# A new order of the engine programs behind the last pair of chunks

## The chip, the cores and the metric

The kernel runs on one core of a Trainium2 chip. The core has five engines with a program each: TensorE (PE in the profile), VectorE (DVE), ScalarE (ACT), GpSimd (POOL) and SyncE (SP, which here only issues DMAs). Each engine works through its own program strictly in the written order and waits on semaphores that the others raise. The metric is the device time of one launch in microseconds, shown as the median of a few runs. Everything is computed in 32-bit floats, but for a few one-hot matrices in bf16.

## The reference

One layer of a network over x, 2048 tokens by 128 features, in two blocks:

1. `x1 = x + attn(layernorm(x))`, where `attn` is a state-space block (Mamba-2 form): its own layer norm, a projection to a gate z, to channels xBC and to step sizes dt, a causal convolution of four taps over xBC with SiLU, a scan over chunks of tokens (within a chunk a masked and decayed product, between chunks a carried state), then `y * silu(z)`, an RMS norm over 256 features, the output projection, and the residual.
2. `x2 = x1 + ffn(layernorm(x1))`, where `ffn` is a mixture of 8 experts with a capacity of 160 tokens each. A token goes to the expert with the largest router logit, `rank` counts how many tokens before it chose the same expert, and if the rank is below 160 the token passes through its expert's MLP (128 to 512 to 128). A token with no place left passes through one shared overflow MLP (`ow1`, `ow2`) in its stead.

The rank of a token depends on all the tokens before it, so the last tokens must be normed, routed and ranked before every place in the experts' buffers is known.

## The kernel before

The 2048 tokens are 16 chunks of 128, worked through in 8 pairs. After a preparation of the whole sequence (norm, projections, convolution, decays), every engine runs a function `pair(i)` for i from 0 to 7. The pairs 3 to 6 are a loop; pair 7 (`PAIRS - 1`, `last` in the code) is written out behind it and then followed by a tail of single calls. Behind the tail comes the expert stage.

A pair works at three depths at once. Pair i computes the scan of chunks 2i and 2i+1; it ends chunk 2i-1 (RMS factor, projection, residual) and the second layer norm of pair i-1; and it routes, ranks and scatters pair i-2. The steps for one chunk c, or for a pair q, and their lines:

- **The scan's end, chunk c.** DVE multiplies y by the gate into `yg` (L1344). ACT squares and sums it (`sum_squares`, L700). POOL makes the RMS factor `rms` from that (`rms_factor`, L498 and L503). PE transposes `yg` (`turn_yg`, L959), ACT copies it out (`take_ygT`, L705), PE projects it (`project`, L968), and DVE adds `rms` times the projection to x (`residual`, L1350).
- **The second norm, pair q.** DVE takes statistics and aggregates them (`ln2_stats` L1355, `ln2_aggregate` L1360). POOL makes factor and shift of them in four small instructions, from `ve` (L508) to `nm` (L516), in `ln2_factor`. ACT applies them to both chunks (`ln2`, L721, into `rowC`; for the last pair L796, into `row_last`).
- **Routing, pair q.** PE transposes the normed rows (`turn_xf`, L975), ACT copies them out as `xfT` (`take_xfT`, L712), PE makes the logits (`router`: a bias product L982, then L985), DVE chooses the expert (`choose`, L1369 to L1379), PE ranks the tokens with a triangular matrix (`rank`, L1017 to L1019), DVE makes slot numbers (`slots`, L1384 to L1398).
- **The overflow MLP, pair q.** PE multiplies `xfT` by four blocks of `wo1` (`hidden`, L995; `hidden_last`, L1005, for the last pair), ACT applies bias and ReLU (L737, L742), PE multiplies by `wo2` in two tiles of 128 tokens (`overflow_tile`, L1026), DVE mixes the result into the output rows (`finish`, L1403 and L1411), SP stores them (`store_pair`, L345).
- **The scatter, pair q.** ACT copies the normed rows to `rowS` (`keep_rows`, L730), which waits until all scatters before it have landed. POOL raises the token numbers (L528) and starts two indirect DMAs, one for each chunk of the pair (L534; for the last pair L575), that write the rows to their slots in device memory.

Behind the last pair's scatter, SP reads all the slots back (L378), once every scatter has landed. The expert stage transposes them (L1098) and runs the eight experts' products (L1112, L1126) and transposes (L1136) on PE. POOL adds the results to the stored output by ten indirect DMAs (L586). These wait for the stores of all pairs.

In the tail, some waits tie the order of one engine to another. `router(6)` on PE writes to PSUM bank 5, where the overflow product of pair 5 lies, and waits until `finish(5)` has read it (`ov_read`). `rank(6)` shares bank 6 with the hidden blocks and waits until ACT has read three of them. `hidden(6, 2)` and `hidden(6, 3)` wait until ACT has read the block two before in the same bank. `keep_rows(6)` waits for the landing of both DMAs of `scatter(5)`, as does the last instruction of `slots(6)`.

Names count from 0: `NT - 1` is chunk 15, `PAIRS - 1` is pair 7, `PAIRS - 2` is pair 6, and `PAIRS - 3` is pair 5.

Of the kernel before, what the change touches and what calls it, by code (L numbers as in the profile page):

```python
# [75 lines left out]
def build(nc, x, sheet, in_w, out_w, router_w, ow1, ow2, w1, w2, out):  # L76
    with ExitStack() as ctx:
# [308 lines left out]
        def _(pool):  # L386
# [118 lines left out]
            def ln2_factor(q):  # L505

                pool.wait_ge(mv2_ready, 2 * q + 2)
                pool.tensor_tensor(ve2[:, :], mv2[:, :, 1], eps[:, 0:2], ALU.add).then_inc(ve2_ready, 1)  # L508
                pool.tensor_tensor(nmean[:, :], mv2[:, :, 0], minus[:, :], ALU.mult).then_inc(ve2_ready, 1)
                pool.wait_ge(ve2_ready, 2 * q + 2)  # L510
                if begun(q):

                    pool.wait_ge(xf_ready, 2 * q)
                pool.tensor_tensor(rs2[:, :], ve2[:, :], mhalf[:, 0:2], ALU.pow).then_inc(rs2_ready, 1)  # L514
                pool.wait_ge(rs2_ready, q + 1)
                pool.tensor_tensor(nm2[:, :], nmean[:, :], rs2[:, :], ALU.mult).then_inc(nm2_ready, 1)  # L516

            def pass_waits():

                pool.tensor_tensor(passed[:, :], eps_sum[:, :], eps_sum[:, :], ALU.add).then_inc(passes, 1)  # L520

            def scatter(q):


                pool.wait_ge(rowS_ready, q + 1)
                pool.wait_ge(tok_ready, q + 1)
                tok_c = rowS[:, :, D:ROW].bitcast(I32)
                pool.tensor_tensor(tok_c, tok_c, pair_step[:, :].unsqueeze(2), ALU.add).then_inc(tok_ready, 1)  # L528
                pool.wait_ge(tok_ready, q + 2)
                pool.wait_ge(slot_ready, q + 1)  # L530
                pool.wait_ge(filled, 16)
                pass_waits()
                for j in range(2):
                    pool.indirect_dma_start(slots_dram, bass.IndirectOffsetOnAxis(ap=sloti[:, j:j + 1], axis=0),  # L534
                                            rowS[:, j, :], None, bounds_check=SLOTS - 1, oob_is_err=False).then_inc(scattered, 16)

            weighted(0, 0)
            weighted(1, 1)
# [26 lines left out]
                pair(i)  # L565
            pair(PAIRS - 1)
            rms_factor(NT - 1, 1)
            scatter(PAIRS - 3)
            ln2_factor(PAIRS - 1)
            scatter(PAIRS - 2)  # L570

            pool.wait_ge(xf_ready, 2 * PAIRS)
# [19 lines left out]
        def _(act):  # L592
# [80 lines left out]
            def chunk_decay(c, k, i):  # L673

                act.wait_ge(csb_in[k], 16 * i + 16)
                if begun(c - 1):

                    act.wait_ge(m_ready, c - 1)
                for h in range(H):
                    last = act.activation(decay[:, k, h * P:(h + 1) * P], csb[:, k, h * P:(h + 1) * P], ACT.Exp,  # L680
                                          bias=ncs_all[:, bass.ds(c * H + h, 1)])
                last.then_inc(decay_ready, 1)
# [68 lines left out]
            def pair(i):  # L751
                last = isinstance(i, int) and i >= PAIRS - 1

                if begun(i):
                    take_ygT(2 * i - 1, 1)
                    sum_squares(2 * i - 1, 1)
                if begun(i - 1):
                    take_xfT(i - 2)
                scale_off(2 * i + 1, 1)
                if begun(i - 1):  # L760
                    hidden(i - 2, 0)
                    hidden(i - 2, 1)
                if not last:
                    chunk_decay(2 * i + 2, 0, i + 1)
                if isinstance(i, int) and i < 2:
                    for g in LATE_Z[i]:
                        gate(g)

                sum_squares(2 * i, 0)
                take_ygT(2 * i, 0)  # L770
                if begun(i - 1):
                    hidden(i - 2, 2)
                    hidden(i - 2, 3)
                if not last:
                    scale_off(2 * i + 2, 0)
                if begun(i - 1):
                    keep_rows(i - 2)
                if not last:
                    chunk_decay(2 * i + 3, 1, i + 1)
                if begun(i):  # L780
                    ln2(i - 1)

# [2 lines left out]
            with act.Fori(3, PAIRS - 1) as i:  # L785
                pair(i)
            pair(PAIRS - 1)
            sum_squares(NT - 1, 1)
            take_ygT(NT - 1, 1)
            take_xfT(PAIRS - 2)  # L790
            for b in range(FB - 1):
                hidden(PAIRS - 2, b)

            act.wait_ge(nm2_ready, PAIRS)
            for j in range(2):
                act.activation(row_last[:, j, 0:D], x_all[:, 2 * (PAIRS - 1) + j, :], ACT.Identity,  # L796
                               bias=nm2[:, j:j + 1], scale=rs2[:, j:j + 1]).then_inc(xf_ready, 1)
            keep_rows(PAIRS - 2)
            hidden(PAIRS - 2, FB - 1)
            take_xfT(PAIRS - 1, 3)  # L800
            for b in range(FB):
                hidden_last(b)
# [34 lines left out]
        def _(pe):  # L837
# [158 lines left out]

            def hidden_last(b):

                if b != 1:

                    pe.wait_ge(hid_ready, (PAIRS - 1) * FB + (b - 1 if b else 0))
                else:

                    pe.wait_ge(rank_step, 2 * PAIRS - 1)
                pe.matmul(bank[7 - b % 2][:, 0:2 * P], wo1[:, b * P:(b + 1) * P], xfT[:, :], start=True, stop=True).then_inc(hid_done, 1)  # L1005
# [30 lines left out]
            def pair(i):  # L1036
                last = isinstance(i, int) and i >= PAIRS - 1

                front(2 * i + 1, 1, i)
                if begun(i):  # L1040
                    turn_yg(2 * i - 1, 1)
                diag(2 * i, 0)
                if isinstance(i, int) and i < 2:
                    for g in LATE_Z[i]:
                        z_proj(g)
                if begun(i - 1):
                    turn_xf(i - 2)
                if begun(i):
                    project(2 * i - 1, 1)
                if begun(i - 1):  # L1050
                    router(i - 2)
                    hidden(i - 2, 0)
                    hidden(i - 2, 1)

                if not last:
                    front(2 * i + 2, 0, i + 1)
                turn_yg(2 * i, 0)
                diag(2 * i + 1, 1)
                if begun(i - 1):
                    hidden(i - 2, 2)  # L1060
                    hidden(i - 2, 3)
                project(2 * i, 0)
                if begun(i - 1):
                    rank(i - 2)
                    overflow(i - 2)

# [2 lines left out]
            with pe.Fori(3, PAIRS - 1) as i:  # L1069
                pair(i)  # L1070
            pair(PAIRS - 1)
            turn_yg(NT - 1, 1)
            turn_xf(PAIRS - 2)
            project(NT - 1, 1)
            router(PAIRS - 2)
            for b in range(FB):
                hidden(PAIRS - 2, b)
            rank(PAIRS - 2)

            turn_xf(PAIRS - 1, row_last, 3)  # L1080
            router(PAIRS - 1, 1)
            hidden_last(0)
            rank(PAIRS - 1, 0)

            pe.wait_ge(ov_read, PAIRS - 2)
            overflow_tile(PAIRS - 2, 0, bank[5], hT)
            for b in range(1, FB):
                hidden_last(b)
            overflow_tile(PAIRS - 2, 1, bank[5], hT).then_inc(ov_done, 1)
            pe.wait_ge(hid_ready, PAIRS * FB - 2)  # L1090
            overflow(PAIRS - 1, bank[4], hT_last)

# [68 lines left out]
        def _(dve):  # L1161
# [260 lines left out]
            def pair(i):  # L1422
                last = isinstance(i, int) and i >= PAIRS - 1

                scores(2 * i + 1, 1)
                carry_state(2 * i + 1)
                summed(2 * i, 0)
                mix(2 * i + 1, 1)
                gate_y(2 * i, 0)
                if begun(i):  # L1430
                    residual(2 * i - 1, 1)
                    ln2_stats(i - 1)
                if begun(i - 1):
                    choose(i - 2)

                if last:
                    dve.wait_ge(st2_ready, 2 * (i - 1) + 2)
                    dve.wait_ge(nm2_ready, i - 1)
                    ln2_aggregate(i - 1)
                else:  # L1440
                    scores(2 * i + 2, 0)
                    carry_state(2 * i + 2, i - 1 if begun(i) else None)
                    if begun(i):
                        ln2_aggregate(i - 1)
                summed(2 * i + 1, 1)
                if not last:
                    mix(2 * i + 2, 0)
                gate_y(2 * i + 1, 1)
                residual(2 * i, 0)
                if begun(i - 1):  # L1450
                    slots(i - 2)
                if begun(i - 1):
                    finish(i - 2)

            pair(0)
# [12 lines left out]
            dve.wait_ge(st2_ready, 2 * q + 2)  # L1468
            dve.wait_ge(nm2_ready, q)
            ln2_aggregate(q)  # L1470
            choose(q - 1)
            slots(q - 1)
            choose(q, 1)
# [61 lines left out]
```

## Time and profile before

| | |
|---|---|
| runs | 211.29, 214.27 and 214.48 us; median 214.27 us |
| the profiled execution | 211.06 us, of which the span from its first to its last instruction is 209.0 us |
| PE (matmul) | busy 162.4 us, 78% of the span |
| DVE | busy 142.2 us, 68% |
| POOL | busy 137.1 us, 66% |
| ACT | busy 120.8 us, 58% |
| PE's granted clock, mean | 0.901 of full speed |

All times in the trace count from the first instruction. Full speed of PE's clock is 2.4 GHz; 0.50 in a row is its other level, 1.2 GHz. The busy shares are averages over stages that differ much; the change touches only the stretch from about 159 us, the end of pair 7's scan, to about 178 us, where the expert stage begins. "Issue" in the chain of waits is time in which an engine waited for nothing that the profile shows. A matmul in 32-bit floats shows as two records, so a product over 128 tokens with 512 hidden features shows as eight. Spans on POOL are rough.

### The profile page before, as it was taken

The numbers are of one execution on the slowest core, as the hardware profiler recorded it, in microseconds if no ns is written. First come the engines' busy times: TensorE is split into PE (matmuls) and PEld (weight loads), VectorE is DVE, ScalarE is ACT, GpSimd is POOL, SyncE is SP. The second block draws the span as 40 slices with busy tenths as digits, with TensorE's granted clock in tenths as the row PEclk, the third lists the DMA queues.
The fourth block names the chain that finished last, engine by engine and source line by source line (L and its number), as shares of the span: only waits on it lengthen the run. The fifth ranks groups of instructions, "written<-read, shape, count | busy, mean of one in ns | idle before, by whom it ended". The sixth has DMA issues, their size and how long they took to land.

```text
span 209.0 us, 3749 instructions
## 1 busy us (share of the span) xinstructions
PE 162.4 (78%) x907; PEld 121.3 (58%) x907; DVE 142.2 (68%) x454; ACT 120.8 (58%) x334; POOL 137.1 (66%) x215
## 2 busy tenths in 40 slices
PE   0179972197538999599999999999999769699930
PEld 0146631053223666466877778777878558699820
DVE  2695799999954458288897888898987631544400
ACT  2047595428655469878878778778776342334310
POOL 2371689885968525375779798888976743036883
PEclk9999997559755579999999999999999988999996
DMA  5800050100611241612433525256040100503342
GB/s 140 271 2 0 28 149 0 50 3 9 188 50 50 84 155 45 178 40 69 158 119 108 166 70 174 76 184 180 18 121 22 36 8 21 160 3 30 35 38 25
DMA packets 19615, 17.04 MB, mean 82 GB/s; under 512 B 4062, under 2 KB 14444, under 8 KB 19601
## 3 DMA queue, kind: packets, MB, share of 16 engines
q1 hardware_dynamic: 17648, 15.56, 24.9%
q0 software_dynamic: 1952, 1.32, 4.7%
q8 instruction: 5, 0.08, 0.2%
q14 instruction: 10, 0.07, 0.1%
HBM read 12.24 MB, written 4.50 MB: 80 GB/s over the span
## 4 chain that ended last, share of the span: by engine, by line
POOL 27%; DVE 21%; PE 21%; issue 19%; DMA 5%; POOLq 2%; ACT 1%; SPq 1%; DVEq 0%; ACTq 0%
DVE late L1206 6%; POOL slots_dram L534 4%; DVE acc L1206 4%; PE bank L1112 4%; POOL xdt L493 3%; POOL xw L486 3%; POOL dxs L494 3%; POOL rs L514 3%; POOL rms L503 3%; PE bank L1126 3%; DMA x_all<-in_x 2%; POOL msq L498 2%; PE bank L864 2%; POOL out_rows L586 2%; PE bank L855 2%
## 5 line engine op out<-in xcount | busy, mean ns | idle before, releaser
L586 POOL DMA_INDIRECT out_rows<-raw,tok x10 | 15.6, 1556 | 9.6 <-ACT raw L821 6.8
L680 ACT ACTIVATE late<-csb,ncs_all 128x128 f32<-128x128 f32 x64 | 20.3, 400 | 0.0
L737 ACT ACTIVATE late<-bank,par 128x256 f32<-128x256 f32 x28 | 12.7, 473 | 12.0 <-PE bank L995 12.0
L534 POOL DMA_INDIRECT slots_dram<-rowS,sloti x14 | 14.6, 1041 | 5.9 <-issue 5.9
L688 ACT ACTIVATE y_off<-bank,ex_all 128x64 f32<-128x64 f32 x64 | 14.7, 317 | 5.7 <-PE bank L941 5.6
L885 PE MATMUL bank<-ident,cv 128*128 128x128 f32 x32 | 8.7, 361 | 12.0 <-ACT cv L628 7.5
L949 PE MATMUL bank<-xdt,m_t 128*128 128x64 f32 x128 | 17.3, 281 | 0.6 <-issue 0.6
L949 PEld LDWEIGHTS bank<-xdt,m_t 128*128 128x128 f32 x128 | 16.3, 200 | 1.7 <-issue 1.5
L498 POOL TENSOR_TENSOR msq<-ssq,eps_sum 128x1 f32<-128x1 f32 x16 | 5.0, 310 | 17.8 <-ACT junk L700 17.8
L995 PE MATMUL bank<-xfT,wo 128*128 128x256 f32 x56 | 15.4, 397 | 0.1
L1320 DVE SCALAR_TENSOR_TENSOR state<-state,ex_all,bank 64x64 f32<-64x64 f32 x64 | 13.5, 267 | 2.8 <-PE bank L941 2.8
L864 PE MATMUL bank<-xnT,win 128*128 128x512 f32 x24 | 15.4, 776 | 0.0
L1026 PE MATMUL bank<-wo,late 128*128 128x128 f32 x112 | 15.2, 290 | 0.0
L1026 PEld LDWEIGHTS bank<-wo,late 128*128 128x128 f32 x112 | 13.9, 200 | 0.1
L400 POOL TENSOR_TENSOR r<-v,mhalf 128x4 f32<-128x4 f32 x8 | 8.7, 1084 | 7.5 <-DVE v L1177 7.5
L603 ACT ACTIVATE raw<-bank 128x512 f32<-128x512 f32 x12 | 7.1, 591 | 11.0 <-PE bank L864 11.0
L1329 DVE SCALAR_TENSOR_TENSOR m_t<-late,cb 128x512 f32<-128x512 f32 x16 | 13.2, 828 | 0.0
L436 POOL TENSOR_TENSOR tap<-raw,par 128x512 f32<-128x512 f32 x4 | 5.7, 1434 | 10.6 <-DVE acc L1206 5.1
L885 PEld LDWEIGHTS bank<-ident,cv 128*128 128x128 f32 x32 | 3.9, 169 | 14.7 <-ACT cv L628 7.2
L848 PE MATMUL bank<-ident,xn 128*128 128x128 f32 x16 | 3.9, 390 | 10.9 <-DVE xn L1186 10.9
L486 POOL TENSOR_TENSOR xw<-xs_all,w_all 128x256 f32<-128x256 f32 (+1 forms) x16 | 10.7, 674 | 2.3 <-DVE w_all L1298 2.3
L494 POOL TENSOR_TENSOR dxs<-xs_all,dskip 128x256 f32<-128x256 f32 x16 | 12.2, 763 | 0.0
(176 smaller groups left out, 480.3 us busy)
## 6 DMA issues: line engine op xcount, KB each, us to landing
csb<-cs_dram SPq DMA_DIRECT2D x16, 256.0 KB, 3.5
w1s<-in_w SPq DMA_DIRECT2D x8, 256.0 KB, 3.6
w2s<-in_w SPq DMA_DIRECT2D x8, 256.0 KB, 4.0
x_all<-in_x SPq DMA_DIRECT2D x4, 256.0 KB, 5.0
bc_dram<-cv SPq DMA_DIRECT2D x4, 256.0 KB, 2.4
bcT<-bc_dram SPq DMA_DIRECT2D x16, 64.0 KB, 2.6
out_rows<-outrow SPq DMA_DIRECT2D x7, 128.0 KB
slots_dram<-fill SPq DMA_DIRECT2D x1, 645.0 KB, 5.5
```

The lines of the kernel that those rows point to most:

```text
L486: pool.tensor_tensor(by_head(xw[:, k, :], HD), by_head(xs_of(c), HD), heads(w_all[:, bass.ds(c * H, H)], HD), ALU.mult).then_inc(xw_ready, 1)
L494: pool.tensor_tensor(dxs[:, k, :], xs_of(c), dskip[:, :], ALU.mult).then_inc(dxs_ready, 1)
L534: pool.indirect_dma_start(slots_dram, bass.IndirectOffsetOnAxis(ap=sloti[:, j:j + 1], axis=0), rowS[:, j, :], None, bounds_check=SLOTS - 1 ...
L586: pool.indirect_dma_start(out, bass.IndirectOffsetOnAxis(ap=tok[:, t:t + 1], axis=0), yrow[:, t, :], None, bounds_check=T - 1, oob_is_err= ...
L680: last = act.activation(decay[:, k, h * P:(h + 1) * P], csb[:, k, h * P:(h + 1) * P], ACT.Exp, bias=ncs_all[:, bass.ds(c * H + h, 1)])
L688: last = act.activation(y_off[:, k, h * HD:(h + 1) * HD], bank[2 * k][:, h * HD:(h + 1) * HD], ACT.Copy, scale=ex_all[:, 0, bass.ds(c * H ...
L864: pe.matmul(bank[1 + m][:, :], win[:, DI + m * P:DI + (m + 1) * P], xnT[:, g * GW:(g + 1) * GW], start=True, stop=True).then_inc(xbc_done, 1)
L949: last = pe.matmul(y_bank[k][:, DI + h * HD:DI + (h + 1) * HD], m_t[:, k, h * P:(h + 1) * P], xdt[:, k, h * HD:(h + 1) * HD], start=True, ...
L995: pe.matmul(bank[6 + b % 2][:, 0:2 * P], wo1[:, b * P:(b + 1) * P], xfT[:, :], start=True, stop=True).then_inc(hid_done, 1)
L1026: last = pe.matmul(to[:, j * D:(j + 1) * D], h[:, b, j * P:(j + 1) * P], wo2[:, b, :], start=(b == 0), stop=(b == FB - 1))
L1206: dve.scalar_tensor_tensor(out=to, in0=raw[:, m, g * GW + k:(g + 1) * GW + k], scalar=col(C_CONVW + m * TAPS + k), in1=before, op0=ALU.mul ...
L1320: last = dve.scalar_tensor_tensor(out=of_head, in0=of_head, scalar=ex_all[0:N, 2, bass.ds(c * H + h, 1)], in1=bank[1][0:N, P + h * HD:P + ...
```

## The change

No instruction is added and none is removed. The order changes behind pair 7's scan, on four engines:

- **ACT**: `sum_squares` and `take_ygT` of chunk 15 go ahead of `ln2(6)`. The last norm's two activations (`row_last`) go ahead of the third and fourth ReLU of pair 6, where they stood behind the third; the fourth ReLU goes ahead of `keep_rows(6)`.
- **PE**: in pair 7, `turn_yg` of chunk 15 goes ahead of the overflow product of pair 5, and `project` of chunk 15 stands between its two tiles. In the tail, the first overflow tile of pair 6 goes ahead of `router(7)`, the second behind it and ahead of `rank(7)`; `hidden_last(0)` goes behind `rank(7)`.
- **DVE**: `finish(5)` leaves pair 7 and stands behind the last `ln2_aggregate`.
- **POOL**: `ln2_factor(7)` goes between the two DMAs of `scatter(5)`, where it stood behind both.

```diff
@@ POOL @@
-            def scatter(q):
+            def scatter_half(j):
+                pool.indirect_dma_start(slots_dram, bass.IndirectOffsetOnAxis(ap=sloti[:, j:j + 1], axis=0),
+                                        rowS[:, j, :], None, bounds_check=SLOTS - 1, oob_is_err=False).then_inc(scattered, 16)
+
+            def scatter_waits(q):
                 pool.wait_ge(rowS_ready, q + 1)
...
                 pass_waits()
+
+            def scatter(q):
+                scatter_waits(q)
                 for j in range(2):
-                    pool.indirect_dma_start(...)
+                    scatter_half(j)
...
             rms_factor(NT - 1, 1)
-            scatter(PAIRS - 3)
+            scatter_waits(PAIRS - 3)
+            scatter_half(0)
             ln2_factor(PAIRS - 1)
+            scatter_half(1)
             scatter(PAIRS - 2)
@@ ACT, in pair(i) @@
                     chunk_decay(2 * i + 3, 1, i + 1)
+                if last:
+                    sum_squares(NT - 1, 1)
+                    take_ygT(NT - 1, 1)
                 if begun(i):
                     ln2(i - 1)
@@ ACT, the tail @@
             pair(PAIRS - 1)
-            sum_squares(NT - 1, 1)
-            take_ygT(NT - 1, 1)
             take_xfT(PAIRS - 2)
-            for b in range(FB - 1):
+            for b in range(FB - 2):
                 hidden(PAIRS - 2, b)
             act.wait_ge(nm2_ready, PAIRS)
             for j in range(2):
                 act.activation(row_last[:, j, 0:D], ...)
+            for b in range(FB - 2, FB):
+                hidden(PAIRS - 2, b)
             keep_rows(PAIRS - 2)
-            hidden(PAIRS - 2, FB - 1)
             take_xfT(PAIRS - 1, 3)
@@ PE, hidden_last(b) @@
-                if b != 1:
-                    pe.wait_ge(hid_ready, (PAIRS - 1) * FB + (b - 1 if b else 0))
-                else:
+                if b >= 2:
+                    pe.wait_ge(hid_ready, (PAIRS - 1) * FB + b - 1)
+                if b == 1:
                     pe.wait_ge(rank_step, 2 * PAIRS - 1)
@@ PE, in pair(i) @@
-                if begun(i - 1):
+                if last:
+                    rank(i - 2)
+                    turn_yg(NT - 1, 1)
+                    overflow_tile(i - 2, 0, bank[5], hT)
+                    project(NT - 1, 1)
+                    overflow_tile(i - 2, 1, bank[5], hT).then_inc(ov_done, 1)
+                elif begun(i - 1):
                     rank(i - 2)
                     overflow(i - 2)
@@ PE, the tail @@
             pair(PAIRS - 1)
-            turn_yg(NT - 1, 1)
             turn_xf(PAIRS - 2)
-            project(NT - 1, 1)
             router(PAIRS - 2)
             for b in range(FB):
                 hidden(PAIRS - 2, b)
             rank(PAIRS - 2)
             turn_xf(PAIRS - 1, row_last, 3)
+            overflow_tile(PAIRS - 2, 0, bank[5], hT)
             router(PAIRS - 1, 1)
-            hidden_last(0)
+            overflow_tile(PAIRS - 2, 1, bank[5], hT).then_inc(ov_done, 1)
             rank(PAIRS - 1, 0)
-            pe.wait_ge(ov_read, PAIRS - 2)
-            overflow_tile(PAIRS - 2, 0, bank[5], hT)
-            for b in range(1, FB):
+            for b in range(FB):
                 hidden_last(b)
-            overflow_tile(PAIRS - 2, 1, bank[5], hT).then_inc(ov_done, 1)
             pe.wait_ge(hid_ready, PAIRS * FB - 2)
             overflow(PAIRS - 1, bank[4], hT_last)
@@ DVE, in pair(i) and the tail @@
-                if begun(i - 1):
+                if begun(i - 1) and not last:
                     finish(i - 2)
...
             ln2_aggregate(q)
+            finish(q - 2)
             choose(q - 1)
```

## Rows read from the trace of the kernel before

**Rows 1.** The chain of waits, from the fifth scatter to the read-back: start, duration, what.
```profile
163.28 0.92 POOL slots_dram L534
...
164.64 0.97 POOL slots_dram L534
...
165.62 0.21 POOL ve L508
...
166.85 0.20 POOL nm L516
...
168.62 0.28 ACT xfT L712
...
168.95 0.62 PE bank L985 x4
...
171.59 0.17 DVE slot_last L1398
...
172.59 0.97 POOL slots_dram L575
...
173.86 2.12 DMA slots_dram<-row_last,slot_last
...
176.43 3.39 DMA tap<-slots_dram
```

**Rows 2.** DVE in order of time: start, duration, line, operation, tiles, [idle before].
```profile
159.21 0.43 DVE L1344 TENSOR_TENSOR yg<-y_skip,sz_all 128x256 f32<-128x256 f32 x1
...
161.51 0.42 DVE L1403 TENSOR_TENSOR ovb<-bank,par 128x256 f32<-128x256 f32 x1 [0.70 <-PE bank L1026]
...
162.98 0.35 DVE L1350 SCALAR_TENSOR_TENSOR x_all<-bank,rms,x_all 128x128 f32<-128x128 f32 x1 [0.29 <-PE bank L968]
...
163.89 0.25 DVE L1360 BATCH_NORM_AGGREGATE mv<-st 128x2 f32<-128x6 f32 x2
```

**Rows 3.** PE in order of time, pair 7's end and the tail.
```profile
159.44 2.03 PE L1026 MATMUL bank<-wo,late 128*128 128x128 f32 x16
161.31 0.38 PE L959 MATMUL bank<-ident,yg 128*128 128x128 f32 x2
...
162.16 0.71 PE L968 MATMUL bank<-wout,ygT 128*128 128x128 f32 x4 [0.25 <-ACT ygT L705]
...
163.59 2.37 PE L995 MATMUL bank<-xfT,wo 128*128 128x256 f32 x8
...
168.01 0.44 PE L975 MATMUL bank<-ident,row_last 128*128 128x128 f32 x2 [1.61 <-ACT row_last L796]
...
170.73 1.98 PE L1026 MATMUL bank<-wo,late 128*128 128x128 f32 x8
...
175.59 1.95 PE L1026 MATMUL bank<-wo,hT_last 128*128 128x128 f32 x16
179.00 0.66 PE L1098 MATMUL bank<-ident,tap 128*128 128x128 f32 x4 [1.47 <-DMA tap<-slots_dram]
```

**Rows 4.** ACT, then POOL, in order of time, around chunk 15.
```profile
160.05 0.88 ACT L721 ACTIVATE rowC<-x_all,nm,rs 128x128 f32<-128x128 f32 x2 [0.15 <-POOL nm L516]
...
164.31 0.90 ACT L737 ACTIVATE late<-bank,par 128x256 f32<-128x256 f32 x2 [1.92 <-PE bank L995]
...
161.40 0.19 POOL L498 TENSOR_TENSOR msq<-ssq,eps_sum 128x1 f32<-128x1 f32 x1 [1.39 <-ACT junk L700]
```

**Rows 5.** Busy us by stretch: length, PE, PEld, DVE, ACT, POOL, clock, DMA share, GB/s.
```profile
30.90:35.40 4.50, 0.09 (x2) 0.06 (x1) 4.46 (x9) 3.01 (x7) 4.24 (x5) 0.88 0.06 23
...
60.60:75.30 14.70, 13.65 (x38) 8.24 (x39) 7.04 (x20) 8.75 (x24) 7.47 (x12) 0.50 0.24 80
...
84.30:86.60 2.30, 0.17 (x2) 0.05 (x1) 0.62 (x1) 2.27 (x5) 1.20 (x2) 1.00 0.47 97
...
170.70:174.20 3.50, 3.50 (x15) 2.89 (x16) 0.77 (x6) 0.47 (x1) 2.27 (x3) 0.52 0.06 16
...
180.10:192.10 12.00, 12.00 (x92) 12.00 (x91) 5.72 (x16) 4.61 (x15) 4.61 (x4) 1.00 0.15 18
```

More of the change, by code:

```diff
@@ L532, in scatter @@
                 pass_waits()
+            def scatter(q):
+                scatter_waits(q)
                 for j in range(2):
-                    pool.indirect_dma_start(slots_dram, bass.IndirectOffsetOnAxis(ap=sloti[:, j:j + 1], axis=0),
-                                            rowS[:, j, :], None, bounds_check=SLOTS - 1, oob_is_err=False).then_inc(scattered, 16)
+                    scatter_half(j)
             weighted(0, 0)
```

## The prediction, made before the changed kernel was run

> **What bounds the kernel now.** The table of busy shares comes first: PE is busy for 78% of the span, and still no engine bounds the stretch that the change touches. There the chain of waits has to be read [rows 1]. It goes through one engine after the other: POOL's two indirect DMAs for pair 5, then POOL's four small norm instructions (`ve` at 165.62 to the end of `nm` at 167.05, 1.43 us), then ACT's norm and copy (the copy ends at 168.90), PE's logits at 168.95, DVE's slot numbers at 171.59, the last scatter, its landing (173.86 + 2.12) and the read-back (176.43 to 179.82). The norm stands behind both DMAs of the scatter: the second one starts at 164.64 and `ve` starts 0.98 later, though DVE's aggregation had ended at 163.89 + 0.25 = 164.14 [rows 1, 2]. That is what the change moves.
>
> DVE's list shows the gated y of chunk 15 ready at 159.21 + 0.43 = 159.64 [rows 2]. PE turns it only at 161.31, since the 16 records of pair 5's overflow product hold it from 159.44 on (1.87 us to the next start, 0.94 for one tile of 8) [rows 3]. ACT squares it only behind `rowC`, and POOL's `msq` idles 1.39 us for that, until 161.40 [rows 4]. So there are three places with work that nobody on the chain needs. Behind the tail, PE is the bound again: 12.00 us busy of 12.00 from 180.10 on, at full clock [rows 5].
>
> **The change, step by step.** The times are sums on the clock of this trace.
>
> *Chunk 15's end.* PE turns `yg` at 159.7 (0.38), then runs the first tile of pair 5's overflow, 0.94, to 160.9. ACT is free at 159.9 (160.05 less the 0.15 that it idled, [rows 4]), squares, and copies the turned tile from 160.2 to 160.6. The projection follows the tile at 160.9 where it started at 162.16 [rows 3], 1.25 earlier. The squares end 1.0 earlier, so `msq` starts at 160.4 and `rms` is there at 161.2, ahead of the projection's end (160.9 + 0.6). The residual had to wait 0.29 for the projection and started at 162.98 [rows 2]; now it starts at 161.6. Gain 1.4; the aggregation ends at 162.75. `ln2(6)` goes back on ACT by the 0.9 of squares and copy, to end near 161.4. PE needs it only behind the second tile, at 162.25, so that costs nothing.
>
> *The norm factor.* POOL's block starts with `msq`, 1.0 earlier: the first DMA runs at 162.25 instead of 163.28 and ends near 163.25 [rows 1]. Then the four norm instructions, whose input has been there since 162.75, end at 164.7 instead of 167.05: gain 2.3. The DMA that is moved starts near 165.1 and lands at 167.2 to 167.4, by the 2.12 from start to landing of the last scatter [rows 1]. Waiting for it are `keep_rows(6)` and the last instruction of `slots(6)`. Before, it started at 164.64 and so landed near 166.8, under other work.
>
> *ACT's norm.* `row_last` stands behind two ReLUs, so the factor's 2.3 isn't its gain. `finish(5)` is now behind the aggregation: its read (0.42) ends at 163.1, and `router(6)` on PE waits for it. The hidden products of pair 6 start near 163.9 instead of 163.59, and the two ReLUs, 0.90, move from 164.31 to 164.6 [rows 3, 4]. `row_last` runs from 165.5 to 166.35 (0.88, as `rowC`); it ended at 167.96. Gain 1.6. The rest of `finish(5)` and its store come 1.2 later; SP has nothing behind that store until the read-back, so nothing waits.
>
> *PE behind it.* `rank(6)` stands ahead of `turn_xf(7)` and needs the third ReLU, now behind `row_last`: 166.7. So `turn_xf(7)` starts at 166.85 instead of 168.01 [rows 3]: of the 1.6, 1.15 is left. Then comes the first overflow tile of pair 6, 0.94, up to 168.0, the bias product, and the logits at 168.3 instead of 168.95: gain 0.65. ACT has two ReLUs, `keep_rows` and the copy `xfT` to do by then, and ends at about 167.9, so the tile, not ACT, comes last. The second tile lies beside DVE's choice, most of the 1.16 us between the logits' end (168.95 + 0.62) and the product behind `rank(7)` at 170.73 [rows 1, 3], and costs nothing at full clock.
>
> *To the read-back.* From the logits on each step is as long as before. POOL's `scatter(6)` follows `keep_rows(6)`, which gains about 0.5, and ends just as the last slot numbers come. I take 0.6 for the last scatter and the read-back. The bounds: nothing, where the landing holds ACT, and 1.15, where the tile is hidden. The rows reach PE at 178.4 instead of 179.0.
>
> *What PE does meanwhile.* Before, PE worked through two tiles, `hidden_last` and the last overflow product from 170.73 to 175.59 + 1.95 = 177.54, in part at the low clock, and then idled 1.47 [rows 3]. Now both tiles are done before `rank(7)`; what stands behind it is 2.37 + 1.95 (by the rows of the same products) from 170.0 on: PE ends near 174.3 and then idles to 178.4, about 4.1 us. Here I leave the chain and ask for the clock. In the 4.41 us in which PE stood still before 35.35, the clock fell (mean 0.88 over that stretch); in 2.1 us of idling around 85.5 it did not [rows 5]. The new gap is near the first. The Trainium skill, "TensorE: Matmul & The Clock Gate", Part 1 (The HAM clock gate), calls the low level the default, which only activity lifts. By that rule the longer pause is a harm of this change, and the row of the 4.41 us agrees.
>
> *The price.* The low level is 1.2 GHz: 8 overflow records took 1.98 at it and 16 took 1.95 at the full clock [rows 3]. The shortest low stretch of the tail is the 3.5 us from 170.70, 0.52 in the mean [rows 5]. If the next one is as long, between none and all of it lies over the dense expert products, which PE bounds: 0 to 1.75 lost. I take the middle, 0.9.
>
> **Sum.** −0.6 + 0.9 = +0.3 us against the profiled execution's own 211.06: 211.4. That execution is at the lower of two levels that the times show, with 211.29; the two others are 214.27 and 214.48, and the median, 214.27, lies 3.2 above it. Against the median the sum is 214.6. The steps touch nothing that tells the levels apart, and a median of a few runs can fall on either. So the number stands halfway between these two, at 213.0, with the same mechanism at both.
>
> **Rivals.**
>
> 1. *The clock stays up through the pause.* For it: no fall in 2.1 us, nor in the 1.47 of now. Against: the pause is about 4 us. Then the sum is −0.6: 210.5, or 213.7 at the upper level.
> 2. *The gain is eaten on the way*: the moved DMA lands late, or the clock is low under the first tile of pair 6, which then takes 1.98 in place of 0.94 ahead of the logits. Gain 0 or −0.4, and the pause's 0.9 on top: 212 to 212.4, or 215.2 to 215.6. Against the low clock there: PE is busier ahead of it than it was before 170.7.
> 3. *Slower: the clock does not come back in the expert stage.* From 60.60 to 75.30 PE was busy for 13.65 of 14.70 us and stayed at 0.50 all through [rows 5], so being busy is not always enough. If all of the 12.00 us of experts' products went at half speed, it would cost up to 6: 216.5 from the lower level, up to 220 from the upper. It is slower by over 2% (4.3 us) from about 9.8 us of low clock on. Against: the 3.5 us from 170.70 with the same kind of dense products brought the clock back.
> 4. *The second level is part of what moves*: the low stretches of PE's clock are where runs of one kernel can differ, and the tail has one of them. If the new order sits at the lower level throughout, with the gain of up to 1.15, the time is 209.9, 2.0% under the median. Nothing in one trace speaks for it, beyond the low stretch that it takes away at 170.70.
>
> **How the numbers follow.** Chances: the sum as above 0.50, the first rival 0.25, the second 0.13, the third 0.05, the fourth 0.07. The range goes from 210.0 (first rival at the lower level, with half of the rest of its bound) to 215.6 (second rival at the upper level). It leaves out the third, the fourth and the ends of both levels, under 2 in 10. About 2% is what a measurement of this kernel can tell from no change. Of the cases only the fourth, and the first with a favourable draw of levels, reach below −2%: 0.08. Above +2%: the third, and a little of the second: 0.06. Within: 0.86.
>
> **What would show it.** `turn_yg` of chunk 15 near 159.7 and the residual near 161.6; `nm` ending near 164.7, but `row_last` only at 165.5; the logits near 168.3, with the tile's end ahead of them; the last scatter 0.6 earlier; a pause of about 4 us on PE ahead of the rows' transposes, and a stretch at 0.50 that reaches into the experts' first products. The prediction is wrong if the logits come over 1.2 us earlier or none, if PE's pause is under 2 us, or if the expert stage is more than 2 us longer.

## The result, and the profile after

The changed kernel is slower by about 1%: the ratio of its time to the time before is 1.0113, with a 95% interval from 1.0081 to 1.0144. On some 211 us that is 2.4 us more, where the sum said 0.3. The medians over all 12 runs of each, 213.1 us after and 213.63 before, say nothing against it: the ratio leaves out disturbed runs, the profiled one after among them, and all 12 together spread over some 6 us in either kernel.

The profiled execution after has a span of 213.4 us. It is not to be held against the 209.0 of before as a whole: it had already lost 2.4 us by 160 us, ahead of the change. What can be compared is the time from one event that the change doesn't touch. I take the start of chunk 15's gated y, the first row of [rows 2]. It starts at 159.21 before and at 161.65 after, and from there to the end of the span it is 49.79 us before and 51.75 us after, 1.96 more. All the steps can be read on that scale.

DVE in the changed kernel, in order of time (start, duration, line, operation), answering to [rows 2]:

```profile
161.65 0.42 DVE L1354 TENSOR_TENSOR yg<-y_skip,sz_all 128x256 f32<-128x256 f32 x1
...
164.02 0.35 DVE L1360 SCALAR_TENSOR_TENSOR x_all<-bank,rms,x_all 128x128 f32<-128x128 f32 x1 [0.78 <-PE bank L978]
...
164.93 0.25 DVE L1370 BATCH_NORM_AGGREGATE mv<-st 128x2 f32<-128x6 f32 x2
```

POOL and ACT, around the last norm:

```profile
164.61 1.05 POOL L523 DMA_INDIRECT slots_dram<-rowS,sloti  x1 [0.53 <-issue]
165.69 0.33 POOL L508 TENSOR_TENSOR ve<-mv,eps 128x2 f32<-128x2 f32 x1
...
167.17 0.20 POOL L516 TENSOR_TENSOR nm<-nmean,rs 128x2 f32<-128x2 f32 x1
167.90 1.03 POOL L523 DMA_INDIRECT slots_dram<-rowS,sloti  x1 [0.54 <-issue]
...
174.57 1.09 POOL L583 DMA_INDIRECT slots_dram<-row_last,slot_last  x1 [0.64 <-issue]
...
167.84 0.87 ACT L805 ACTIVATE row_last<-x_all,nm,rs 128x128 f32<-128x128 f32 x2
168.61 0.82 ACT L745 ACTIVATE late<-bank,par 128x256 f32<-128x256 f32 x2
170.20 0.42 ACT L738 ACTIVATE rowS<-rowC 128x256 f32<-128x256 f32 x1 [0.76 <-DMA slots_dram<-rowS,sloti]
170.52 0.37 ACT L720 ACTIVATE xfT<-bank 128x256 f32<-128x256 f32 x1
```

PE, answering to [rows 3]:

```profile
162.12 0.44 PE L969 MATMUL bank<-ident,yg 128*128 128x128 f32 x2
162.40 1.06 PE L1036 MATMUL bank<-wo,late 128*128 128x128 f32 x8
163.29 0.61 PE L978 MATMUL bank<-wout,ygT 128*128 128x128 f32 x4
...
169.29 0.42 PE L985 MATMUL bank<-ident,row_last 128*128 128x128 f32 x2
169.54 1.06 PE L1036 MATMUL bank<-wo,late 128*128 128x128 f32 x8
...
170.94 0.61 PE L995 MATMUL bank<-wrt,xfT 128*128 128x8 f32 x4
...
174.93 2.11 PE L1036 MATMUL bank<-wo,hT_last 128*128 128x128 f32 x16
181.03 1.11 PE L1108 MATMUL bank<-ident,tap 128*128 128x128 f32 x4 [3.99 <-DMA tap<-slots_dram]
182.74 0.69 PE L1108 MATMUL bank<-ident,tap 128*128 128x128 f32 x2 [0.60 <-DMA tap<-slots_dram]
183.22 3.83 PE L1122 MATMUL bank<-raw,w1s 128*128 128x160 f32 x16
```

Up to the read-back everything is earlier: counted from chunk 15's gated y, the residual by 1.40 (2.37 after, 3.77 before), the end of `nm` by 2.12, the end of `row_last` by 1.69, the logits by 0.45 (9.29 and 9.74), the last scatter by 0.46, the rows at PE by 0.41 (19.38 and 19.79). Then PE has idled 3.99 us where it idled 1.47 [rows 3], and everything behind is later: the 4 transposes take 1.11 instead of 0.66, and the first add of result rows on POOL comes 9.98 us behind the first rows instead of 7.45. These windows of the changed kernel, in the columns of [rows 5], show why: PE's clock is at 1.00 when the pause begins, falls in it, and is still at 0.50 through 3.00 us of wholly busy expert products.

```profile
177.00:179.40 2.40, 0.03 (x1) 0.00 (x0) 1.03 (x3) 0.00 (x0) 0.00 (x0) 1.00 0.07 15
179.50:181.00 1.50, 0.00 (x0) 0.00 (x0) 0.00 (x0) 0.00 (x0) 0.00 (x0) 0.50 1.01 279
181.00:183.20 2.20, 1.58 (x6) 1.18 (x7) 0.00 (x0) 0.38 (x1) 0.00 (x0) 0.50 0.74 205
183.20:186.20 3.00, 3.00 (x14) 3.00 (x13) 1.29 (x3) 0.68 (x2) 0.20 (x1) 0.50 0.01 2
186.30:191.00 4.70, 4.70 (x38) 4.70 (x37) 1.84 (x6) 2.12 (x6) 0.00 (x0) 1.00 0.01 3
```

### The profile page after: what moved, and what is told of

It reads as the page before. It is cut to its first block, busy times and chain, and to the rows that moved or that the text cites. A ratio compares the mean times of both kernels' runs of the same rounds, so it can differ in the third digit from the quotient of the medians.

```text
span 213.4 us, 3749 instructions
## 1 busy us (share of the span) xinstructions
PE 165.7 (78%) x907; PEld 123.4 (58%) x907; DVE 141.2 (66%) x454; ACT 120.5 (56%) x334; POOL 137.4 (64%) x215
## 4 chain that ended last, share of the span: by engine, by line
POOL 28%; PE 21%; issue 20%; DVE 18%; DMA 5%; ACT 3%; POOLq 2%; SPq 1%; DVEq 0%; ACTq 0%
DVE late L1216 6%; POOL slots_dram L523 5%; PE bank L1122 4%; POOL xdt L493 3%; DVE acc L1216 3%; PE bank L874 3%; POOL xw L486 3%; POOL dxs L494 3%; POOL rms L503 3%; POOL rs L514 3%; DMA x_all<-in_x 3%; PE bank L1136 3%; POOL msq L498 2%; DMA tap<-slots_dram 2%; POOL out_rows L594 2%
## 5 line engine op out<-in xcount | busy, mean ns | idle before, releaser
L1036 PE MATMUL bank<-wo,late 128*128 128x128 f32 x112 | 14.5, 279 | 0.0
L1036 PEld LDWEIGHTS bank<-wo,late 128*128 128x128 f32 x112 | 13.2, 192 | 0.0
L883 PE MATMUL bank<-win,xnT 128*128 128x256 f32 x32 | 11.2, 512 | 2.1 <-ACT sz_all L624 2.1
L1360 DVE SCALAR_TENSOR_TENSOR x_all<-bank,rms,x_all 128x128 f32<-128x128 f32 (+1 forms) x16 | 5.5, 345 | 10.2 <-PE bank L978 6.6
```

Source lines behind the costliest of these rows:

```text
L1036: last = pe.matmul(to[:, j * D:(j + 1) * D], h[:, b, j * P:(j + 1) * P], wo2[:, b, :], start=(b == 0), stop=(b == FB - 1))
```

## The experiments

Three theories stood at the outset. **A**: the longer pause lets the clock fall, and the experts' first products pay. **B**: the stores of pairs 6 and 7, the latter now issued 0.5 us behind the former instead of 1.3, slow the read-back; its second part reached PE 1.7 us behind the first, where it was 0.9 in the kernel before. **C**: the new order on ACT, DVE and POOL costs by itself. A fourth, **D**, came from ACT's wait of 0.76 on a DMA above: the moved DMA's landing holds the logits.

The timed ratios have intervals of ±0.3 to 1.2%, about as wide as the effects, so most verdicts rest on the traces, of which there is one for each kernel and two for the changed one. The table has them on the scale from chunk 15's gated y: each value is a start, in the columns "PE ends" and "end" an end, less the start of `yg` in that trace.

```
                        logits  last scatter  PE ends  rows at PE  pause  first add  add-rows   end
before                    9.74     13.38       18.32     19.79     1.47    27.24      7.45    49.79
changed                   9.29     12.92       15.39     19.38     3.99    29.36      9.98    51.75
changed, again (e8)       9.29     12.93       15.39     19.45     4.05    29.01      9.56    51.59
e1  four idle products    9.30     12.93       15.40     19.54     0.71    27.00      7.46    49.52
e6  two idle products     9.29     12.93       15.39     19.42     2.31    26.84      7.42    49.38
e2  stores behind         9.30     12.93       15.39     19.44     4.05    28.05      8.61    50.54
e3  e1 and e2             9.30     12.94       15.40     19.39     0.55    27.26      7.87    49.64
e4  PE's tail of before   9.30     12.93       17.90     19.24     1.34    26.69      7.45    49.15
e5  PE's new tail alone  10.39     14.03       16.49     20.44     3.95    29.88      9.44    52.22
e7  e4, copy first        8.53     12.60       15.89     18.83     2.94    27.30      8.47    49.81
e9  e7, two idle prod.    8.54     12.59       15.89     18.99     1.39    26.42      7.43    48.78
e10 e9, scatter whole     9.10     13.05       17.69     19.37     0.00    26.80      7.43    49.17
```

("Logits" is the start of the last pair's router product. "Pause" is PE's idle time right ahead of the first transpose, and "add-rows" the time from the rows at PE to the first add; in e1, e3, e6, e9 and e10 the idle products lie between PE's last useful product and it.)

**The pause filled, wholly and by half.** Idle products behind the last overflow product; they are read by nobody.

```diff
             overflow(PAIRS - 1, bank[4], hT_last)
+            for _ in range(4):      # e6: range(2)
+                pe.matmul(bank[2][:, 0:512], ident[:, :], wo1[:, 0:512], start=True, stop=True)
```

> The changed kernel with four idle products on PE (identity by wo1, 512 columns, into a PSUM bank that nobody reads before it is overwritten) in the pause between the last overflow product and the transposes of the rows read back. Theory A (PE's clock falls in the pause and the first expert products run at 1.2 GHz): the transposes and the first 16 records of the experts' first product run at full clock, that block takes about 2.3 us instead of 3.8, and the time falls by 1.5 to 1.9 us against the changed kernel, to within 1 us of the kernel before. Theory B (the loss is the read-back, slowed by the stores of the last two pairs): under 0.4 us of gain. Rival C (the moved order itself is slower): no gain, or a loss of the products' own time where they end after the rows arrive.

> The changed kernel with two idle products in the pause instead of four, so that about 2.3 us of it stay. Theory A: the clock stays up as in the 2.1 us pause of the trace before, the end lies at 49.5 from chunk 15's gated y, as with four. If the length of the pause is not what counts (any pause, or the time of the fall by chance): a stretch at 0.50 in the first expert products, and an end between 50.5 and 51.8.

Ratios to the kernel before: 0.9949 (0.9895 to 1.0002) with four, 1.003 (0.9959 to 1.0101) with two. PE with four, then with two:

```profile
174.11 3.60 PE L1103 MATMUL bank<-wo,ident 128*128 128x512 f32 x8
178.42 0.66 PE L1110 MATMUL bank<-ident,tap 128*128 128x128 f32 x4 [0.71 <-DMA tap<-slots_dram]
...
179.57 2.34 PE L1124 MATMUL bank<-raw,w1s 128*128 128x160 f32 x16
```

```profile
174.74 1.88 PE L1103 MATMUL bank<-wo,ident 128*128 128x512 f32 x4
178.94 0.66 PE L1110 MATMUL bank<-ident,tap 128*128 128x128 f32 x4 [2.31 <-DMA tap<-slots_dram]
...
180.06 2.34 PE L1124 MATMUL bank<-raw,w1s 128*128 128x160 f32 x16
```

Nothing else was changed, the rows come when they came, and the first 16 records are back at 2.34 us from 3.83. The end is 2.1 to 2.4 us earlier than in the two traces of the changed kernel, more than the 1.5 to 1.9 expected of the first. With four products the timed ratio shows it too, since its interval ends below the 1.0081 at which the changed kernel's begins; with two it overlaps. A holds; B and C can't explain it. The pause of 2.1 us on which the second expectation leaned is no safe guide, though: the same pause of PE, 2.13 to 2.20 us long and ending between 85 and 90 us, left the clock at 1.00 in nine of the twelve traces here, and in three (changed, e8, e10) the clock fell within some 0.1 us of its end. That 2.31 us were short enough in e6 is what one trace shows.

**The stores behind the read-back, and both.** SP waits for all three parts of the read-back ahead of the last two stores.

```diff
+            for n in range(3):
+                sp_q.wait_ge(rows_in[n], 16)
             store_pair(PAIRS - 2)
             store_pair(PAIRS - 1, outrow_last)
```

> The changed kernel with the stores of pairs 6 and 7 issued only when all three parts of the read-back have landed. Theory B: the second part of the rows reaches PE 0.9 us behind the first, as in the kernel before, not 1.7, and the time falls by about 0.7 us against the changed kernel; the pause of about 4 us and the low clock stay. Theory A: the gain is 0 to 0.3, since the clock, not the second part, holds the first products.

> Both of the above. If A and B add up: about 2.4 us less than the changed kernel, which is 0.3 to 0.6 us less than the kernel before, ratio 0.997 to 0.999. If A is all: the same as the fill alone, ratio about 1.000 to 1.003. Rival C: no better than the changed kernel, 1.011.

Ratios 1.0091 (1.0029 to 1.0154) and 0.9899 (0.9831 to 0.9967). The stores alone leave the loss: the clock fell again in a pause of 4.05 us. This trace ends 1.2 us earlier than the first one of the changed kernel, because the low stretch was shorter here (next paragraphs), not because the rows came sooner: the first product starts 1.35 behind the first rows, and in the second trace of the changed kernel, with the stores where they were, it is 1.33. With the pause filled, the stores moved behind make no gain (49.64 against 49.52), so the timed 0.99, from six runs, is more than its trace can explain. B falls: e1 has the stores where the changed kernel has them, 0.51 us apart, and its second part reaches PE 0.87 behind the first; in e3, with the stores behind, it is 1.29. What makes the second part late stays open. It costs something by itself: e3's first add comes 0.41 later behind the first rows than e1's, both at full clock.

**PE's tail undone, and PE's tail alone.** The first is the changed kernel with PE's order behind `rank(6)` as in the kernel before, the second is the kernel before with only that part of the change.

```diff
# e4, on the changed kernel; e5 is the reverse, on the kernel before
# (the waits in hidden_last go back with it, not shown)
             turn_xf(PAIRS - 1, row_last, 3)
-            overflow_tile(PAIRS - 2, 0, bank[5], hT)
             router(PAIRS - 1, 1)
-            overflow_tile(PAIRS - 2, 1, bank[5], hT).then_inc(ov_done, 1)
+            hidden_last(0)
             rank(PAIRS - 1, 0)
-            for b in range(FB):
+            pe.wait_ge(ov_read, PAIRS - 2)
+            overflow_tile(PAIRS - 2, 0, bank[5], hT)
+            for b in range(1, FB):
                 hidden_last(b)
+            overflow_tile(PAIRS - 2, 1, bank[5], hT).then_inc(ov_done, 1)
```

> The changed kernel with PE's tail in the order of before (router(7), hidden_last(0), rank(7), then the first overflow tile, hidden_last 1 to 3, the second tile); the rest of the change stays. Theory A: PE's pause shrinks from 4.0 to about 2 us, the clock stays up into the expert stage, the logits of the last pair are no longer behind a tile and come about 1.1 us earlier than in the kernel before: ratio about 0.994 to 0.997. Rival C (the moved order on ACT, DVE and POOL is what costs): still slower than before, 1.005 or more.

> The kernel before with nothing of the change but PE's tail (both overflow tiles of pair 6 and hidden_last as in the changed kernel). All times from the start of chunk 15's gated y. Theory A (the pause and the clock): the logits come about 0.5 us later than before, at 10.2, since a tile stands ahead of them; PE ends its overflow products near 16.4 and pauses for about 3.9 us; the clock falls, the first result rows are added 8.6 to 10.0 us behind the first rows read back (7.45 before), and the end lies at 51.5 to 53, ratio 1.008 to 1.016. Rival C (ACT's, DVE's and POOL's new order is what costs): only the 0.5, ratio 1.002.

Ratios 1.001 (0.9948 to 1.0072) and 1.0127 (1.0004 to 1.025). PE in the first, then in the second:

```profile
167.35 0.61 PE L995 MATMUL bank<-wrt,xfT 128*128 128x8 f32 x4 [0.91 <-ACT xfT L720]
...
174.00 1.95 PE L1036 MATMUL bank<-wo,hT_last 128*128 128x128 f32 x16
177.29 0.66 PE L1111 MATMUL bank<-ident,tap 128*128 128x128 f32 x4 [1.34 <-DMA tap<-slots_dram]
```

```profile
178.92 1.77 PE L1095 MATMUL bank<-ident,tap 128*128 128x128 f32 x6 [3.95 <-DMA tap<-slots_dram]
180.48 3.91 PE L1109 MATMUL bank<-raw,w1s 128*128 128x160 f32 x16
```

PE's tail alone makes the whole loss and more: the logits 0.65 later for the tile ahead of them, then the pause and the slow products, 52.22 against 49.79. Without it the rest of the change gains 0.64 by the trace (49.15), which the timed ratio can't tell from nothing. C falls. One expectation missed: the logits of e4 came no earlier than in the changed kernel (9.30), though no tile stood ahead of them: PE waited 0.91 for ACT's copy.

**The copy ahead of `keep_rows(6)`.** That wait is the one that theory D names. On e4:

```diff
-            keep_rows(PAIRS - 2)
             take_xfT(PAIRS - 1, 3)
+            keep_rows(PAIRS - 2)
```

> The changed kernel with PE's tail of before, and on ACT the copy xfT of the last pair ahead of keep_rows(6). Theory D (the last pair's logits are held by keep_rows(6), which waits for the landing of the moved DMA): the logits come at 8.5 to 8.6 from chunk 15's gated y instead of 9.30, and the slot numbers at 11.2. POOL's scatter(6) still starts behind keep_rows at 8.55, so the last scatter stays at 12.9 and the end at 49.1. Rival (PE or ACT's ReLUs hold the logits): 9.2 to 9.3 as before the swap.

The logits come at 8.53, as D says. Ratio 1.0019 (0.9962 to 1.0076). The last scatter gains only 0.32 of that, at 12.60, since POOL then goes from one indirect DMA to the next without a wait; expected was no gain there. The end missed by 0.7: PE was done at 15.89, paused 2.94, and the clock fell. In e4 it had been low from 169.5 to 172.9 already, under PE's last products, which made PE end at 17.90 and left a pause of 1.34.

```profile
174.90:177.30 2.40, 0.00 (x0) 0.00 (x0) 1.04 (x3) 0.00 (x0) 0.00 (x0) 1.00 0.47 119
177.50:180.70 3.20, 2.88 (x12) 2.71 (x13) 0.69 (x1) 0.58 (x2) 0.20 (x1) 0.50 0.63 178
180.90:185.00 4.10, 4.10 (x33) 4.10 (x32) 1.75 (x6) 1.56 (x4) 0.00 (x0) 1.00 0.02 4
```

**The changed kernel once more**, for the spread of the price.

> The changed kernel once more, for a second profile. Theory A: from chunk 15's gated y to the first rows read back everything within 0.2 us of the first profile (rows at 19.4); the clock falls in the pause again, but how much of the experts' first products it takes can differ: the first add 8.6 to 10.0 us behind the first rows. If the late second part of the rows (1.7 us behind the first) belongs to this order: again 1.5 or more; if it is chance: 0.9 to 1.3.

Up to the rows it is the first trace within 0.07 us. The clock fell again, and the price was 9.56 − 7.45 = 2.1 us instead of 2.5. Its low stretch is as long as the first one's, 6.8 us, but its second part of the rows was not late: the six transposes follow one another without a wait, and the first product starts 1.33 us behind the first rows, where it was 2.19. So some 0.4 of the 2.5 seems to be the late second part and not the clock. These are its windows at the low clock:

```profile
179.10:180.60 1.50, 0.00 (x0) 0.00 (x0) 0.00 (x0) 0.00 (x0) 0.00 (x0) 0.50 1.02 293
180.70:182.00 1.30, 1.30 (x7) 1.16 (x8) 0.00 (x0) 0.38 (x1) 0.00 (x0) 0.50 1.02 288
182.00:185.80 3.80, 3.80 (x16) 3.80 (x16) 1.37 (x3) 1.04 (x4) 0.20 (x1) 0.50 0.03 10
```

**A better order, and POOL's part in it.** e9 is e7 with two idle products; e10 is e9 with `ln2_factor(7)` back behind both DMAs of `scatter(5)`.

> The kernel of the copy ahead of keep_rows(6) with PE's tail of before, and two idle products in PE's pause ahead of the rows read back. Theory A: the rows come at 18.8 from chunk 15's gated y, the clock stays up, the first add comes 7.45 us behind them, and the end lies at 48.7 to 48.9, 0.9 to 1.1 us less than the kernel before: ratio 0.995 to 0.997. If the idle products outlast the pause in some runs, up to 0.3 of it is lost. If the clock falls in spite of them: 49.8 as without them.

> The same with POOL's part of the change undone: both DMAs of scatter(5) ahead of the last norm factor. The factor ends 1.3 us later, at 7.0 from chunk 15's gated y, row_last starts at 7.0 instead of 6.2, the copy xfT comes at 8.9 and the logits at 9.3; keep_rows(6) no longer waits for a landing but follows the copy at 9.2 instead of 8.55. If the split of the scatter is worth what it moved, the last scatter comes at 13.0 to 13.2 instead of 12.6 and the end 0.4 to 0.6 later. If the landing that it delays takes it all back: no difference.

e9 ends at 48.78, within the 48.7 to 48.9 expected and 1.01 us ahead of the kernel before, with the clock at 1.00 to the last product. The timed ratio, 0.9964 (0.9903 to 1.0025), agrees in size and doesn't exclude no change. e10 (1.0041, 0.9988 to 1.0094): the last scatter comes 0.46 later and the end 0.39 later, so the split of the scatter is worth about 0.4 us in these two traces, even with the landing that it delays. PE's last products ran at the low clock in e10, from 172.4 to 175.8, so its idle products ended only as the rows came; the rows are 0.38 later than in e9, no more than the scatter, so this held nothing up.

## Why the prediction was wrong

**The clock's part in it was right, the size of its price was not.** The prediction put PE's pause at 4.1 us (3.99) and had the clock fall in it (it did in both traces of this kernel). The step that failed is *The price*: 0.9, between 0 and 1.75. Measured from the first rows to the first add, it is 2.5 and 2.1 us, beyond the upper bound even without the 0.4 of the late second part, and beyond the 2 us that the prediction named as a sign of being wrong. The bound took one low stretch, 3.5 us from 170.70 [rows 5], as the length of any, and halved it. In the changed kernel the low stretch went from about 179.46 to 186.25, 6.8 us, of which 3.0 were dense products and the rest the end of the pause, the transposes and a wait between them. In the second trace and in e5 it was 6.8 us again; in e2 and e7 3.4, at a price of 1.2 and 1.0, inside the bounds. The row that would have warned of longer ones stood in the prediction, from 60.60 to 75.30, and was used only for the extreme case. What decides between the lengths stays open. The Trainium skill, "TensorE: Matmul & The Clock Gate", Part 1 (The HAM clock gate), says that activity releases the throttle. The traces agree in this: the clock came back under dense products, though in the changed kernel only when 3.0 us of them at 100% busy had gone by.

**The sum therefore had the wrong size, and the number made of it the wrong sign.** −0.41 at the rows and +2.53 behind them make 2.12 at the first add, of which the end keeps 1.96; the forecast of +0.3 stood for no change, and the ratio's interval begins at 1.0081. The number 213.0, halfway between two levels, even lay 0.6% under the median of 214.27 that it was held against. That the median after, 213.1, stands beside it is luck. By its own terms the lower end of the range is 210.2, not 210.0. Rival 3, slower by more than 2%, was the same mechanism with too high a price; the truth lay between it and the sum, where no case stood. Rival 1 was refuted for this order, and rival 2 for the low clock under the tile: the tile took 1.06 at full clock. Its other half, the late landing, took 0.2 of the gain. Rival 4 did not come: the lowest of the 12 runs after is 212.36.

**Chunk 15's end** held to the hundredth: the residual 1.40 earlier (1.4), the aggregation ending at 3.53 on the scale (162.75 − 159.21 = 3.54).

**The norm factor** gained 2.12 (2.3): it began where predicted, 4.04 on the scale, but `ve` and `nmean` took 0.1 longer each in their new place, why is open. **ACT's norm** gained 1.69 (1.6), held by the two ReLUs as said, and `turn_xf(7)` 1.16 (1.15).

**The logits** had their bound named wrongly: "the tile, not ACT, comes last". It was ACT, waiting in `keep_rows(6)` for the moved DMA, which landed 2.3 us after its start, about 0.4 later than taken. e4 shows it (no tile, same logits), and so does e7 (the copy ahead, 0.76 earlier). The gain was 0.45 instead of 0.65, and 0.41 instead of 0.6 at the read-back. The lower bound, nothing, named this wait.

**The levels.** That the times of one kernel stand at two levels was too neat: the 12 runs of before go from 209.76 to 216.23 with values all over. What makes them differ lies ahead of 160 us, and the clock seems to be part of it. In the four traces whose `yg` starts at 161.2 or later (changed, e2, e8, e10) the clock is at 0.50 for 3.4 us or more from 21 to 22 us on; in the other eight, where `yg` starts at 157.8 to 159.5, it is not. Three of the four (not e2) have it low from 87 to about 90.5 us too. Why it falls there in some executions only stays open.

## What to carry to other kernels

When work is taken off an engine ahead of a stage that it bounds, ask what the engine does in the time that comes free: here PE was done 2.9 us earlier, and the pause that this made cost about six times what the earlier rows gained. Don't price a fall of the clock by the shortest low stretch of one trace: stretches of 3.4, 6.8 and over 14 us stand in these, so put a case between "no price" and "the whole stage". Where nothing useful can be left in the pause, two products that nobody reads, 1.9 us, kept the price away here, in one trace each of e6 and e9.

## What the runs showed of the hardware

- Pauses of PE ahead of the transposes of up to 2.31 us (e6) left its clock at 1.00; in all five of 2.94 us and more it fell, 0.1 to 2.1 us ahead of the pause's end. The length alone doesn't decide: of the twelve pauses of 2.13 to 2.20 us that end between 85 and 90 us, one in each trace, the clock fell at the end of three.
- Once fallen it stayed at 0.50 for 6.8 us in three of those traces and for 3.4 us in two, with PE busy all but without a break for the last 3.0 to 5.2 us of it, of which 1.6 to 3.9 us were expert products.
- An indirect DMA of 128 rows that starts at 6.25 on the scale held a wait on its landing until 8.55, 2.3 us later; POOL itself was free after 1.03.
